# Three heads instead of two share each token group in the opening of a latent-attention projection

### Which function is being tuned?

```python
def block(x, ctx, g):                      # x 32x112x512, ctx 32x375x128, all float32
    h = layernorm(x)                       # over the 512 features
    q = (h @ Wq.T).reshape(B, S, 16, 128)  # 16 heads
    q = rope(einsum('bshk,hkq->bshq', q, w_kc_q))       # 384 features per head
    q_r = einsum('bshq,hqr->bhsr', q, W_qr)             # 64 per head
    k_r = einsum('bld,hdr->bhlr', rope(ctx), W_kr)
    a = softmax(einsum('bhsr,bhlr->bhsl', q_r, k_r))
    c = einsum('bhsl,bld->bhsd', a, rope(ctx))
    x = x + tanh(g[0]) * (einsum('bhsd,hkd->bshk', c, w_kc_kv).reshape(B, S, 2048) @ Wo.T)
    return x + tanh(g[1]) * ffn(layernorm(x))           # ternary weights, 512 -> 2048 -> 512
```

### Which lines change?

The first stretch takes HR = 3 heads per token group, so it has 24 units instead of 16. The four transposes of the next group's rows lie in three units (one, two, one) instead of two and two. ScalarE normalises a row in the unit before the one that turns it, where it did so in the same unit or the one before. The statistics of a group are measured two groups ahead as before, in the first two of the three units, aggregated and rooted in the second and inverted in the third. GpSimd splits the weights of three heads, not two, before its first rope addition; the loads at the start are reordered for that, and each slot of Wr has a semaphore of its own. The places of the Wvo products and of the feed-forward weight jobs move accordingly.

```diff
--- before.py
+++ after.py
@@ -148,7 +148,7 @@
     x_measured, x_step, x_rooted, normed, x_high = (
         sem("x_measured"), sem("x_step"), sem("x_rooted"), sem("x_normed"), sem("x_high"))
     wq_got, kc_got = sem("wq_got"), sem("kc_got")
-    r_got, wo_got, kv_got = sem("r_got"), sem("wo_got"), sem("kvw_got")
+    r_got, wo_got, kv_got = [sem(f"r_got{i}") for i in range(HR)], sem("wo_got"), sem("kvw_got")
     kc_high, kc_done, wq_high, wq_done, wvo_high, wvo_kept = (
         sem("kc_high"), sem("kc_done"), sem("wq_high"), sem("wq_done"), sem("wvo_high"), sem("wvo_kept"))
     spare_filled, spare_read = sem("spare_filled"), sem("spare_read")
@@ -164,29 +164,37 @@
     block = s.enter_context(nc.Block())
 
 
-    units = [(h, g) for g in range(NG) for h in range(2)] + [(h, g) for h in range(2, H) for g in range(NG)]
+    units = [(h, g) for g in range(NG) for h in range(HR)] + [(h, g) for h in range(HR, H) for g in range(NG)]
     NU = len(units)
-    PAIRED = 2 * NG
+    PAIRED = HR * NG
+    wvo_units = [(PAIRED + 6 * h + 2) | 1 for h in range(H)]
 
     def last_unit(h):
-        return PAIRED - 2 + h if h < 2 else PAIRED + (h - 1) * NG - NG - 1
-
-    wvo_units = [(PAIRED + 7 * h) | 1 for h in range(H)]
+        return PAIRED - HR + h if h < HR else PAIRED + (h - HR + 1) * NG - 1
+
+    def row_use(u, pos):
+
+        g, k = u // HR + 1, u % HR
+        if g >= NG:
+            return None
+        if k != 1:
+            return ("x", g, k // 2 * 3) if pos == 1 else None
+        places = (1, 2) if u % 2 == 0 else (0, 1)
+        return ("x", g, 1 + places.index(pos)) if pos in places else None
 
     def spare_use(u, pos):
 
-        if u < PAIRED:
-            if u + 2 < PAIRED and (u % 2, pos) in ((0, 1), (0, 2), (1, 0), (1, 1)):
-                return "x", u // 2 + 1, ((0, 1), (0, 2), (1, 0), (1, 1)).index((u % 2, pos))
         if pos == 0 and u % 2 == 0 and 6 <= u <= NU + 4:
             return "e", u // 2 - 3, None
-        if u < PAIRED or u >= NU:
+        if u < PAIRED:
+            return row_use(u, pos)
+        if u >= NU:
             return None
         h, g = units[u]
         if pos == 0 and u in wvo_units:
             return "wvo", wvo_units.index(u), None
-        if pos == 2 and g in (5, 7) and h - 2 < JOBS:
-            return "w", h - 2, (g - 5) // 2
+        if pos == 2 and g in (5, 7) and h - HR < JOBS:
+            return "w", h - HR, (g - 5) // 2
         return None
 
     start_uses = [("x", 0, b) for b in range(GB)]
@@ -236,7 +244,7 @@
         def load_r(h):
             if h >= HR:
                 sp.wait_ge(spare_filled, use_number("e", last_unit(h - HR) // 2) + 1)
-            sp.dma_start(Wr[:, h % HR, :], t["Wr"][h]).then_inc(r_got, 16)
+            sp.dma_start(Wr[:, h % HR, :], t["Wr"][h]).then_inc(r_got[h % HR], 16)
 
         def load_wo(h):
             if h >= 1:
@@ -314,20 +322,22 @@
         load_kc(0)
         for b in range(GB):
             load_x(1, b)
+        sp.dma_start(cos_q[:, :, :], t["cos_q"][:, :, :]).then_inc(table_in, 16)
+        sp.dma_start(sin_q[:, :, :], t["sin_q"][:, :, :]).then_inc(table_in, 16)
+        sp.dma_start(gate_x[:, :], t["g_xattn"].rearrange("(a b) -> a b", a=1).to_broadcast((P, 1))).then_inc(table_in, 16)
+        sp.dma_start(gate_f[:, :], t["g_ffn"].rearrange("(a b) -> a b", a=1).to_broadcast((P, 1))).then_inc(table_in, 16)
         load_wq(1)
         load_kc(1)
         for h in range(HR):
             load_r(h)
-        sp.dma_start(cos_q[:, :, :], t["cos_q"][:, :, :]).then_inc(table_in, 16)
-        sp.dma_start(sin_q[:, :, :], t["sin_q"][:, :, :]).then_inc(table_in, 16)
         load_wo(0)
         load_kv(0)
-        sp.dma_start(gate_x[:, :], t["g_xattn"].rearrange("(a b) -> a b", a=1).to_broadcast((P, 1))).then_inc(table_in, 16)
-        sp.dma_start(gate_f[:, :], t["g_ffn"].rearrange("(a b) -> a b", a=1).to_broadcast((P, 1))).then_inc(table_in, 16)
+        load_wq(2)
+        load_kc(2)
         for b in range(GB):
             load_x(2, b)
-        load_wq(2)
-        load_kc(2)
+        load_wq(HR)
+        load_kc(HR)
         for u in range(NU + 5):
             job, step = job_at(u)
             after_use(u, 0)
@@ -335,9 +345,9 @@
             if PAIRED <= u < NU and units[u][1] == 4 and units[u][0] + 2 < H:
                 load_wq(units[u][0] + 2)
                 load_kc(units[u][0] + 2)
-            if u == PAIRED - 1:
-                load_wq(3)
-                load_kc(3)
+            if u == PAIRED:
+                load_wq(HR + 1)
+                load_kc(HR + 1)
             after_use(u, 2)
             if u == PAIRED - 2:
                 load_w(0)
@@ -372,15 +382,15 @@
             pool.wait_ge(wq_high, h + 1)
             nc.gpsimd.tensor_tensor(low_part, wq_in[:, :, :], high.bitcast(F32), ALU.subtract).then_inc(wq_done, 1)
 
-        for h in range(2):
+        for h in range(HR):
             split_wq(h)
             split_kc(h)
         for u in range(1, NU + 1):
             job, step = job_at(u)
-            if u == NG:
-                split_kc(2)
-            if u == NG + 2:
-                split_wq(2)
+            if u == PAIRED - 1:
+                split_wq(HR)
+            if u == PAIRED:
+                split_kc(HR)
             if u > PAIRED and u < NU and units[u][1] == 2 and units[u][0] + 1 < H:
                 split_wq(units[u][0] + 1)
             if u > PAIRED and u < NU and units[u][1] == 1 and units[u][0] + 1 < H:
@@ -460,7 +470,9 @@
             mm.then_inc(big_made, 1)
 
         def absorb(p):
-            pe.wait_ge(r_got, 16 * (max(units[2 * p + e][0] for e in range(2)) + 1))
+            for e in range(2):
+                h = units[2 * p + e][0]
+                pe.wait_ge(r_got[h % HR], 16 * (h // HR + 1))
             if p >= 1:
                 pe.wait_ge(eff_ready, p)
             for m, j in enumerate(ORDER):
@@ -533,6 +545,7 @@
         for use in start_uses:
             read(use)
         root(1)
+        normalise(1, 0)
         for u in range(NU + 5):
             job, step = job_at(u)
             if u < NU:
@@ -541,15 +554,12 @@
                     act.wait_ge(big_made, u - 1)
                 nc.scalar.copy(q_high[:, u % 2, :], bank[:, 6, 0:GT]).then_inc(q_high_ready, 1)
             spare(u, 0)
-            if u + 2 < PAIRED and u % 2 == 0:
-                normalise(u // 2 + 1, 0)
-                normalise(u // 2 + 1, 1)
             spare(u, 1)
-            if u + 4 < PAIRED and u % 2 == 1:
-                root(u // 2 + 2)
-            if u + 2 < PAIRED and u % 2 == 0:
-                normalise(u // 2 + 1, 2)
-                normalise(u // 2 + 1, 3)
+            if u % HR == 1 and u // HR + 2 < NG:
+                root(u // HR + 2)
+            for pos in range(3):
+                if u + 1 < PAIRED and row_use(u + 1, pos):
+                    normalise(*row_use(u + 1, pos)[1:])
             if u % 2 == 0 and 4 <= u < NU + 4:
                 p = u // 2 - 2
                 act.wait_ge(q_r_made, p + 1)
@@ -708,11 +718,14 @@
                     dve.wait_ge(big_made, u - 1)
                 nc.vector.tensor_tensor(q_low[:, u % 2, :], bank[:, 6, 0:GT], q_high[:, u % 2, :].bitcast(F32), ALU.subtract).then_inc(qT_ready, 1)
             spare(u, 1)
-            if u + 4 < PAIRED and u % 2 == 0:
-                for b in range(GB):
-                    measure(u // 2 + 2, b)
-            if u + 4 < PAIRED and u % 2 == 1:
-                aggregate(u // 2 + 2)
+            if u // HR + 2 < NG:
+                if u % HR < 2:
+                    measure(u // HR + 2, 2 * (u % HR))
+                    measure(u // HR + 2, 2 * (u % HR) + 1)
+                if u % HR == 1:
+                    aggregate(u // HR + 2)
+                if u % HR == 2:
+                    invert(u // HR + 2)
             if job is not None and step == 1:
                 weight_scale(job)
             if 1 <= u <= NU:
@@ -720,8 +733,6 @@
             if job is not None and 2 <= step < 6:
                 ternary(job, step - 2)
             spare(u, 2)
-            if u + 4 < PAIRED and u % 2 == 1:
-                invert(u // 2 + 2)
 
 
 def attend(nc, t, w, s, ident, gate_x, bank):
```

### Where does the old version spend its time?

One profiled execution on the slowest core, in us unless ns is written; L12 is line 12 of the kernel. 1 busy time (PEld: TensorE's weight loads), 2 busy tenths in 40 slices (PEclk: granted clock), 3 DMA queues, 4 the chain that ended last, 5 costly groups with the idle time before them and its releaser, 6 DMA issues. The chain is left out here.

```text
span 2214.8 us, 34686 instructions
## 1 busy us (share of the span) xinstructions
PE 2085.3 (94%) x11091; PEld 1633.8 (74%) x11120; DVE 1580.3 (71%) x3435; ACT 1127.9 (51%) x2623; POOL 1682.6 (76%) x1400
## 2 busy tenths in 40 slices
PE   5779999999999999579999999999999999969998
PEld 4556677676767677369998899899998999945554
DVE  6778888777777777356666676666766676659886
ACT  3333233233222222256666666666666666649996
POOL 2337777777765565578889888898889888839998
PEclk8899999999999999789999999999999999989999
DMA  4112332333211211551111121212211112011221
GB/s 126 54 34 102 110 105 94 97 89 102 75 67 61 85 59 43 175 195 43 51 51 51 48 56 47 60 39 61 51 51 47 53 51 56 24 53 48 68 64 47
DMA packets 146181, 154.68 MB, mean 70 GB/s; under 512 B 85562, under 2 KB 116820, under 8 KB 145108
## 3 DMA queue, kind: packets, MB, share of 16 engines
q1 hardware_dynamic: 143892, 144.09, 21.5%
q0 software_dynamic: 2112, 8.39, 1.1%
HBM read 95.81 MB, written 56.63 MB: 69 GB/s over the span
## 5 line engine op out<-in xcount | busy, mean ns | idle before, releaser
L913 POOL TENSOR_SCALAR probs<-probs,r_sum 112x375 f32<-112x375 f32 x512 | 629.1, 1237 | 113.7 <-DVE r_sum L1097 113.5
L398 POOL TENSOR_TENSOR rope<-rope,rope_sin 128x448 f32<-128x448 f32 x384 | 449.0, 1184 | 338.5 <-DVE rope_sin L670 273.6
L1091 DVE TENSOR_REDUCE neg_max<-bank 112x1 f32<-112x375 f32 x512 | 278.2, 543 | 162.1 <-PE bank L961 160.1
L1050 ACT CAST pT<-bank 125x336 fp32r<-125x336 f32 x512 | 225.2, 440 | 238.6 <-PE bank L969 238.2
L1102 DVE TENSOR_TENSOR pT<-bank,pT 125x336 fp32r<-125x336 f32 x512 | 256.1, 500 | 100.8 <-ACT pT L1050 96.5
L1042 ACT ACTIVATE probs<-bank,neg_max 112x375 f32<-112x375 f32 x512 | 297.2, 581 | 45.1 <-DVE neg_max L1091 30.8
L667 DVE TENSOR_TENSOR rope<-bank,cos_q_sb 128x448 f32<-128x448 f32 x384 | 237.2, 618 | 66.0 <-PE bank L406 65.6
L969 PE MATMUL bank<-ident,probs 112*125 112x112 f32 x1536 | 248.0, 270 | 2.5 <-DVE pT L1102 1.5
L969 PEld LDWEIGHTS bank<-ident,probs 112*125 112x125 f32 x1536 | 241.9, 190 | 5.1 <-POOL probs L913 4.2
L542 ACT CAST q_high<-bank 128x448 fp32r<-128x448 f32 x128 | 68.0, 531 | 312.6 <-PE bank L406 312.6
L404 PE MATMUL bank<-xT,WqT 128*128 128x448 f32 x512 | 200.8, 392 | 14.7 <-DVE xT L613 10.4
(11 more groups left out here) (135 smaller groups left out, 4703.7 us busy)
## 6 DMA issues: line engine op xcount, KB each, us to landing
absorbed_scratch<-absorbed SPq DMA_DIRECT2D x128, 224.0 KB, 2.1
QC<-absorbed_scratch SPq DMA_DIRECT2D x128, 224.0 KB, 2.7
rows_then_weights<-in_L_ffn_w SPq DMA_DIRECT2D x8, 1024.0 KB, 5.5
wvo_scratch<-wvo_parts SPq DMA_DIRECT2D x16, 512.0 KB, 2.9
Wvo<-wvo_scratch POOLq DMA_DIRECT2D x4, 2048.0 KB, 18.1
rows_then_weights<-in_x SPq DMA_DIRECT2D x32, 224.0 KB, 2.6
x_rows<-in_x SPq DMA_DIRECT2D x28, 256.0 KB, 4.6
x_scratch<-x_rows SPq DMA_DIRECT2D x28, 256.0 KB, 2.1
```

The costliest lines, as they stand in the source:

```text
L398: nc.gpsimd.tensor_tensor(rope[:, v % RS, j, :], rope[:, v % RS, j, :], rope_sin[:, j, :], ALU.add).then_inc(summed, 1)
L913: nc.gpsimd.tensor_scalar(probs[:, m % PR, :], probs[:, m % PR, :], r_sum[:, 1, m % CH:m % CH + 1], None, ALU.mult).then_inc(scaled, 1)
L1050: nc.scalar.copy(pT[:, n % 2, 0, :, u, :], probs_out(m)).then_inc(p_high, 1)
L1091: nc.vector.tensor_reduce(neg_max[:, m % CH:m % CH + 1], score_in(m), AX.X, ALU.max, negate=True).then_inc(maxed, 1)
```

### What were the times without the change?

| | us |
|---|---|
| three runs | 2208.03, 2211.32, 2216.3 (median 2211.32) |
| the profiled execution | 2216.61, span 2214.8 |
| TensorE busy over the span | 2085.3 (94%) |
| VectorE busy | 1580.3 (71%) |
| ScalarE busy | 1127.9 (51%) |
| GpSimd busy | 1682.6 (76%) |

### What happened to the run time?

Faster: a run takes 1.3% less time than it did.

| | us | ratio to before, 95% interval |
|---|---|---|
| before | 2212.99 median of 4 (2208.03 to 2216.30) | |
| after | 2184.14 median of 4 (2181.47 to 2185.83) | 0.987 (0.9848 to 0.9893) |

The kernel is 28.9 us faster, 1.3%. Span after 2182.7 us against 2214.8 us. The profiled execution of before (2216.61 us) was the slowest of its runs, so the two traces lie 32.1 us apart and a few of those are its own.

A forecast was written before the change was run, and what follows sets the result against it. Interleaved units were held up by a ScalarE and VectorE chain, single-head units by TensorE. Seven groups of 23.7 us plus 19.2 us make 185 us against 203 us, 18 us less: 2193 us, range 2178 to 2206 us.

The forecast's parts named there:

- What bounds the opening: Projection's opening, 38 to 190 us: interleaved units held up by a ScalarE and VectorE chain, 32.5 us of waits; single-head units TensorE-bound.
- The case that would have left a gain of only 9 us: Opening: if the 32 us VectorE idled ahead of its xT reads stay, a group takes about 25 us.
- Normalising a unit ahead removes the 12.9 us wait for rows: Opening's interleaved units: normalising one unit ahead should remove nearly all of the 12.9 us wait for normalised rows.
- Spreading thins the wait for the spare bank: Opening: four transposes over three units instead of two thin the 11.9 us wait for the read that frees the bank.
- halves the wait for the last quarter of the rows: Before the next projection: an absorption behind the last read in every other group halves the 7.7 us wait for xT.
- The pace of a group: Opening: 19.8 us for a group of two heads (9.9 us a unit), 23.7 us for a group of three.
- the waits taken away: Opening: waits removed by the change, about 2.5 us a group, taking a group of three from 26.2 to 23.7 us.
- the terms for the last group and the single units: Opening's first 24 units: last group 19.2 us after, 12.8 us before; eight single-head units of 6.4 us before.
- the forecast's upper bound: Opening: full-clock TensorE work bounds a group near 22 us, a gain of 30 us.
- The strongest way to a slower kernel: Start: third head's weight splits and later third row-group load hold first units 20 us or more; about 2214 us; slower 0.04.

### Why was the prediction right, and where its sum was off?

**The main cause.** The kernel is 28.9 us faster (2184.1 against 2213.0 us) because the four transposes of a group of rows, which share one spare PSUM bank, are spread over three units instead of two, and the third head per group is what gives the third unit. With three heads and the transposes still two and two, and with the rows normalised and measured as late as before, the kernel took 2206.5 us, only 4.9 us less than before (2211.4 us in that set of runs). Spreading them one, two, one took it to 2182.0 us, 24.5 us less. In the old arrangement the second transpose of an even unit was read by VectorE only behind that unit's rope (bank filled at 112.7 us, read at 117.9 us), and TensorE stood 2.85 us ahead of the next transpose. The waits for the bank's reader fell from 11.9 to 1.8 us. How much of the gain the spread has depends on what stands beside it. Alone with the third head it gives all of it (2182.0 us). With the rows prepared a unit early the kernel took 2195.2 us with the transposes two and two and 2184.2 us with them spread, so there it is worth 11.0 us. The early rows alone, at two heads, gave 11.8 us. And about half of the 24.5 us was lost in groups that start in an odd unit, where two and two puts two fills next to each other as the old kernel never did (14.4 of 26.6 us in the traces; the even groups, with the old places, lost 12.2 us). What was not tried is the other way to shorten that wait, VectorE's read put ahead of the rope with the transposes left two and two, so no run shows that three units are needed for the gain.

**What bounds the opening: right.** The forecast read a chain through ScalarE and VectorE as the bound of the interleaved units, with 32.5 us of TensorE's waits between 38 and 190 us. For the same work, TensorE's idle time from the first unit to the last fell from 40.7 to 16.3 us. The case that would have left a gain of only 9 us, that VectorE would go on idling as long ahead of its reads of the turned rows, did not come: over the opening that idle time fell from 37.2 to 18.7 us. The Trainium skill, Perfetto Trace Analysis, Optimization Strategy, says that the same gap repeating on an engine that should be saturated can mean that SBUF or PSUM is short for the next tile. The trace agrees: the gap of 2.5 to 2.9 us that stood before a transpose in four groups was a wait for the one spare bank. It closed here with no bank added.

**Normalising a unit ahead removes the 12.9 us wait for rows: right by itself, and not what paid.** With two heads and only this lead, rows normalised and measured earlier, the wait for rows fell from 15.6 to 4.0 us between 23 and 232 us and the kernel took 2199.5 us, 11.8 us less than before. But with the transposes spread, taking the lead away again cost nothing: 2182.0 us without it, 2184.2 us with it. With the transposes two and two it was worth 11.3 us at three heads as well (2206.5 to 2195.2 us). So in time the gain from preparing the rows early lies wholly within that of the spread: with three heads and the transposes spread, the waits for the bank are 1.9 us and those for rows 1.7 us without it.

**Spreading thins the wait for the spare bank and halves the wait for the last quarter of the rows: the first too small, the second right in its reason.** The wait of a transpose for the bank's reader did not thin but all but vanish (11.9 to 1.8 us). The wait of the next projection for the last quarter was to stay only in every other group, where no absorption stands behind the last read. It stayed in three groups whose last transposing unit is odd and has no absorption, and in the first one, which came before any absorption: seven waits became four, and 9.0 us over the opening became 5.6 us. The step that failed is the share given to the spread: the forecast took the lead as the larger remover and the spread as a refinement, and at three heads the runs show the reverse, 24.5 us for the spread and 11.3 us for the lead, each without the other.

**The pace of a group: the mis-sized term.** The forecast put a group of two heads at 19.8 us and a group of three at 23.7 us. By the starts of the q_high copies, six groups before took 129.6 us (37.2 to 166.8), 21.6 us each, and six groups after 131.2 us (45.3 to 176.5), 21.9 us each. With the transposes left two and two, and the rows prepared as late as before, six groups of three took 154.9 us (47.1 to 202.0), 25.8 us each. So the third head, 6.4 us by itself in the single-head stretch, cost 4.2 us there, and the spread together with the early rows took 3.9 us of a group away. The old group was sized too low because the window of 152 us with its 16 units had single-head units at its end and only 0.4 us was added for them; the new one too high because the waits taken away were put at 2.5 us a group. Seven groups at the measured paces, with the terms for the last group and the single units as forecast, give 215 us before and 172 us after, 43 us less; the first 24 units took 39.1 us less by the trace. Of that, 3.5 us are given back when the weight jobs that moved behind unit 24 are done, 1.2 us were lost ahead of the first unit, and 2.3 us lie behind the projection, which leaves the 32.1 us between the two traces; the trace of before was a long run, and the medians are 28.9 us apart. That the forecast's range held the time is in part luck: its old group was 1.8 us too short and its new one 1.8 us too long, together 25 us of gain left out over seven groups, and the losses just named were not in it.

**The clock: a term that the sum did not have.** Of the 35.6 us gained from the first unit to the last, 11.2 us are TensorE's busy time for the same 3922 matmuls. The granted clock of the opening rose from 0.90 to 0.96. That the clock would rise was not in the sum. It was in the forecast's upper bound, a group near 22 us by TensorE's work at full clock for a gain of 30 us: the new pace of 21.9 us is that bound, and that 30 us came near the 28.9 us measured is luck, as with the old group at its measured 21.6 us the same bound gives 42 us.

**The start: right to be small.** The strongest way to a slower kernel was that splitting a third head's weights before the first rope addition would hold the first units by 20 us. The first q_high copy came at 23.9 us instead of 22.7 us, 1.2 us later. The later units were at the pace of before (664.2 us for the last 103 starts against 660.7 us, the moved jobs included).

### What carries over to other kernels?

Where short jobs share one buffer, count them per unit and look at which long instruction of the reading engine stands between the fill and the read: a transpose whose read was queued behind a 4 us rope kept the bank for over 5 us, and putting fewer transposes in a unit (24.5 us) was worth more than making their input earlier (11 to 12 us), each measured without the other, though about half of the 24.5 us lay in groups whose placement was worse than the old kernel's. Two cures for one chain need not add: here the two together gave no more than the better one alone. And size a pace from the starts of the same event, group after group, rather than from counts in a window that ends in another regime.

### What did the runs show of the hardware?

A wait can cost more than its length. In the kernel before, the transpose and the matmuls behind the 2.85 us wait at 118.6 us ran at the lower of the two levels of the clock, 1.2 GHz: they started 0.37 us apart until about 121.7 us, then 0.20 to 0.21 us apart. The Trainium skill, TensorE: Matmul & The Clock Gate, section "Wait — 56ns, not 53.3ns?", has the start-to-start time of a matmul at the low level as its columns over 1.2 GHz, an estimate of 0.373 us for 448 columns; the trace agrees.

But the same wait does not always bring the lower clock. In the profiled execution of the changed kernel, waits of 0.47 and 1.28 us ended at 105.0 and 106.9 us, and the granted clock was 0.50, the lower level, from 107.2 to 110.5 us; waits of 0.46 and 1.28 us, 45 us later in the same trace, were followed by a clock of 1.00, which is 2.4 GHz (152.1 to 154.3 us). In a second execution of the same kernel, at the place of the first pair, waits of 0.42 and 1.28 us were followed by a clock of 1.00 (106.5 to 108.6 us). In the kernel with three heads, the rows early and the transposes two and two, one wait of 2.68 us was followed by a stretch at 0.60 and one of 2.67 us by a stretch at 1.00. So a low stretch belongs in part to the execution and not to the schedule, and the opening up to unit 24 took 169.8 us in the one execution of the changed kernel and 167.8 us in the other.

It is not the sum of the waits that set the clock either. With three heads, the transposes spread and the rows prepared as late as before, TensorE was idle 17.6 us of the 170.7 us up to unit 24 at a clock of 0.99; the changed kernel was idle 12.0 us of 169.8 us at 0.96, and in its second execution 11.5 us of 167.8 us at 0.97. TensorE's busy time there is 153.1 us in the first and 157.8 and 156.4 us in the other two, so most of the idle time that preparing the rows early took away (5.6 us) came back as busy time (4.7 us). That is one reason why it did not show in the time. What decides the clock in the opening was not settled.
